# The last head's bias in attention: one more key tile of each head group takes it from an identity product on TensorE

### What is the reference?

```python
h = layernorm(x) * (1 + ca) + sa
xn = layernorm(h) * gamma + beta
tok_k, tok_q, tok_v = split(xn @ w_tok.T, 3)
attn = (tok_q . tok_k + pos_q . pos_k) / scale       # (8, 16, 512, 512)
rel = arange(S)[None, :] - arange(S)[:, None] + 256
attn = softmax(attn + bias_table[rel].transpose(2, 0, 1))
x = x + ga * (attn @ tok_v)
x = x + gb * ffn(layernorm(x) * (1 + cb) + sb)       # blockwise fp4 gate, up, down
```

### What was edited?

In each head group the second key tile (u % 4 = 1) joins the fourth in taking head 3's bias on PE. The second function counts DVE's adds of an outer head, for the semaphores; it follows the first. Everything else in the program stands as it was: DVE leaves out the add, PE issues the identity product ahead of the scores into the same bank, and ACT waits on PE and reads PSUM where it waited on DVE and read SBUF.

```diff
         def bias_on_pe(u, o):
-            return o == 1 and u % QT == QT - 1
+            return o == 1 and u % QT in (1, 3)
 
         def biases_on_dve(b, u, o):
             if o == 0:
                 return b * UNITS + u + 1
-            return b * (QT - 1) * NG + (QT - 1) * (u // QT) + min(u % QT + 1, QT - 1)
+            return b * 2 * NG + 2 * (u // QT) + (1, 1, 2, 2)[u % QT]
```

### What did one profiled run look like?

How to read it: one execution, slowest core, us unless ns; L and a number is a source line. 1 busy time by engine, 2 the same in 40 slices (tenths; PEclk the granted TensorE clock), 3 DMA queues, 4 the chain that set the end, 5 groups by cost and what they waited for, 6 DMA issues and landing times. The chain is left out here.

```text
span 972.6 us, 18186 instructions
## 1 busy us (share of the span) xinstructions
PE 798.7 (82%) x4020; PEld 348.4 (36%) x4020; DVE 864.1 (89%) x2114; ACT 646.5 (66%) x1219; POOL 767.7 (79%) x816
## 2 busy tenths in 40 slices
PE   3447889889879889879879889876798888888887
PEld 1223223323323323323323323222354555454554
DVE  3899979989888889889889989986999999999994
ACT  3442889989988989999989988855333333433332
POOL 2476679978878878979879977733789999999994
PEclk9876999999999999999999999989799999999999
DMA  8894212222222222222221222200211121211211
GB/s 299 282 257 156 62 45 67 78 71 66 77 71 66 77 71 66 77 72 64 79 79 56 67 70 65 82 12 6 71 39 44 65 59 38 65 59 38 65 34 49
DMA packets 58235, 76.90 MB, mean 79 GB/s; under 512 B 8168, under 2 KB 48752, under 8 KB 58176
## 3 DMA queue, kind: packets, MB, share of 16 engines
q1 hardware_dynamic: 53120, 63.74, 21.6%
q10 hardware_dynamic: 5056, 12.59, 3.5%
HBM read 58.08 MB, written 17.97 MB: 78 GB/s over the span
## 5 line engine op out<-in xcount | busy, mean ns | idle before, releaser
L1358 DVE CUSTOM_DVE_ANT_0 PS<-PS,arena 128x512 f32<-128x512 f32 x512 | 342.4, 708 | 2.7 <-PE PS L1732 2.2
L1732 PE MATMUL PS<-KS,QS 112*128 112x512 f16 x512 | 198.8, 396 | 47.6 <-DMA KS<-qk_d 26.8
L1067 ACT ACTIVATE PT<-PT 128x512 f32<-128x512 f32 (+1 forms) x288 | 206.4, 719 | 12.8 <-DVE PT L1384 11.5
L1384 DVE TENSOR_TENSOR PT<-PS,arena 128x512 f32<-128x512 f32 x224 | 153.4, 687 | 50.8 <-PE PS L1769 38.1
L1769 PE MATMUL PS<-QS,KS 114*128 114x512 f16 x512 | 166.5, 387 | 23.8 <-ACT PM L1075 10.6
L687 POOL TENSOR_TENSOR PT<-PT,arena 128x512 f32<-128x512 f32 x120 | 151.8, 1274 | 24.8 <-ACT PT L1075 24.6
L1786 PE MATMUL PS<-PT,Vc 128*32 128x512 f32 x768 | 139.0, 615 | 23.3 <-ACT OT L1064 13.4
L687 POOL TENSOR_TENSOR PM<-PM,arena 128x512 f32<-128x512 f32 x120 | 150.7, 1274 | 8.8 <-ACT PM L1075 8.8
L1863 PE MATMUL PS<-WGU,XnT 128*128 128x512 f16 (+1 forms) x576 | 123.9, 371 | 27.1 <-DVE arena L1565 25.0
L1732 PEld LDWEIGHTS PS<-KS,QS 112*128 112x128 f16 x512 | 49.7, 97 | 203.8 <-issue 94.6
L1901 PE MATMUL PS<-WDN,arena 128*128 128x256 f32 (+1 forms) x384 | 99.3, 388 | 3.3 <-ACT arena L1166 3.3
(11 more groups left out here) (167 smaller groups left out, 1513.6 us busy)
## 6 DMA issues: line engine op xcount, KB each, us to landing
qk_d<-QHL SPq DMA_DIRECT2D x32, 256.0 KB, 2.1
QS<-qk_d SPq DMA_DIRECT2D x64, 128.0 KB, 2.8
KS<-qk_d SPq DMA_DIRECT2D x64, 128.0 KB, 2.8
arena<-rows_h ACTq DMA_DIRECT2D x4, 1792.0 KB, 12.6
X<-x SPq DMA_DIRECT2D x8, 512.0 KB, 3.6
MODL<-mod_d SPq DMA_DIRECT2D x16, 256.0 KB, 3.6
wraw<-x SPq DMA_DIRECT2D x8, 512.0 KB, 3.6
x_d<-wraw SPq DMA_DIRECT2D x8, 512.0 KB, 2.9
```

The lines of the kernel that those rows point to most:

```text
L1067: nc.scalar.activation(p, p, ACT.Exp).then_inc(done, 1)
L1358: nc.vector.tensor_tensor_reduce(out=score_bank(N_S * g + t), in0=score_bank(N_S * g + t), in1=G[:, HG * g + t // QT, x0:x0 + S][:, ::-1], ...
L1384: nc.vector.tensor_tensor(PT[:, u % 2, o, :], psT[:, o, :], H32[:, HG * g + OUTER[o], y0:y0 + S][:, ::-1], ALU.add)\
L1732: nc.tensor.matmul(score_bank(N_S * g + t), QS[0:ROWS_S, h, P * qt:P * (qt + 1)], KS[0:ROWS_S, h, :], start=True, stop=True).then_inc(s_re ...
```

### How fast was the old version?

| what | before |
|---|---|
| time, median of 3 runs | 969.52 us (968.38 to 976.58) |
| profiled execution: time / span | 974.38 us / 972.6 us |
| busy in the span: PE / DVE / ACT / POOL | 798.7 / 864.1 / 646.5 / 767.7 us |
| busy in 375 to 440 us (attention): PE / DVE / ACT / POOL | 55.94 / 58.31 / 59.32 / 55.24 of 65 us |
| busy in 700 to 972 us (feed-forward): PE / DVE / ACT / POOL | 233.96 / 255.85 / 98.55 / 239.46 of 272 us |

### What did the forecast say?

The prediction took DVE to set most of the pace, ACT close behind; of at most 19.5 us leaving DVE it counted 40%, about 8 us, and nothing for ACT's PSUM read: 969.5 - 8 = 961.5 us, 8 in 10 between 952 and 974.

### What happened to the run time?

Change in run time: +1.8%.

| what | before | after |
|---|---|---|
| time, median of 4 runs | 968.98 us (968.38 to 976.58) | 989.82 us (986.27 to 991.03) |
| ratio after / before, 95% interval | | 1.018 [1.014, 1.0219] |
| profiled execution: time / span | 974.38 / 972.6 us | 991.03 / 989.2 us |

What follows compares the result with a forecast made beforehand.

Steps and rivals of the forecast that it cites:

- DVE sets most of the pace, ACT close behind: Attention stage: no engine alone at the limit; in 65 us DVE is busy 58.3 us, ACT 59.3; PE meets DVE at every score bank.
- At most 19.5 us leave DVE, of which 40%, 8 us, come off the time: Head 3's bias adds in each second key tile: 32 x 0.61 us leave DVE; 40% taken as gain, about 8 us.
- PE has room for 32 products of 1.02 us: PE in a batch: 9.1 us free against 4 x 1.02 = 4.1 us of new identity products.
- The way to the other side: Identity product delays ACT's middle-head copies; DVE's gain lost, a quarter of 32 x 1.02 us added: 978 us; over 1% slower 0.14.
- ACT's exponential from PSUM in place of SBUF, counted as nothing: ACT's exponential of the moved head reads PSUM instead of SBUF, one pass as before; counted as nothing.
- PE's wait for the key load: Waits for the query and key loads, 11.6 us in the kernel before, were expected to stay.

### Why was the prediction wrong?

The forecast was 8 us faster, 961.5 us, between 952 and 974; the kernel became 20.8 us slower, 989.82 us. Two terms of the forecast's sum failed: the gain on DVE, taken at 8 us, is about nothing, and a cost that the sum held at nothing, the wait of an instruction that the diff does not touch, came to 20.4 us of stall.

The main cause: one small DVE instruction, the product of mean and reciprocal deviation (128x4) that makes a layer norm's shift, began to wait for POOL. It lasted about 0.58 us in six places before and 3.98 us after, 6 x 3.4 = 20.4 us, against a loss of 20.8 us (968.98 to 989.82). With that instruction replaced by four that read one tensor and a per-partition scalar, the changed kernel took 969.98 us against 972.27 for the kernel before, timed again beside it; the same replacement in the kernel before changed nothing (972.48). Moving the instruction alone by one scan in the kernel before, with PE untouched, brought 4.02 us of stall at the same place and 983.98 us.

Step by step:

- *DVE sets most of the pace, ACT close behind.* Not borne out. Taking 32 adds off DVE without giving PE any product (that bias is left out), and with the stall taken away, left 971.24 us against 972.27. Cutting one of ACT's exponentials to one column in the same units (one key tile of four) left 972.71 against 971.76, cutting one of POOL's adds so 971.27 against 971.92.
- *At most 19.5 us leave DVE, of which 40%, 8 us, come off the time.* This is the step that failed for the gain. The size of an add was right (32 fewer, 0.61 us each from start to start), but the share that reaches the end is about nothing, not 40%. The batch kept its period: from that instruction in one batch to the same in the next 349.88 to 421.78 = 71.90 us in the kernel before, 345.79 to 417.66 = 71.87 us without adds and products. The 40% was a choice that no row stood behind. Busy shares of 55 to 59 of 65 us on four engines said only that each had little room, not that one of them set the pace.
- *PE has room for 32 products of 1.02 us.* Right in itself: with the products and without the stall the time is that of the kernel before, 969.98 us, and that without products is no lower, 971.24 us. The forecast took 65 us for about a batch; at 71.90 us PE's room in a batch is a little larger than the 9.1 us counted.
- *The way to the other side: the identity product on PE delays ACT's copies and costs a quarter of its length, 978 us.* The product does delay, but the cost came by another road. Behind it DVE waited 0.32 and 0.67 us for PE, so that the shift instruction came up 0.13 us after the start of a small subtraction on POOL (16x128); without the products it came 0.74 us ahead of it, as in the kernel before (0.52 us). Those tenths of a microsecond decided whether it waited for the rest of one POOL add or for a subtraction and three adds in a row.
- *ACT's exponential from PSUM in place of SBUF, counted as nothing.* Right: 0.59 us from PSUM in the changed kernel against 0.63 from SBUF.
- *What was left out: the step that failed for the loss.* The sum counted the instructions that the diff adds and removes, and nothing for an instruction whose place against another engine moves. Its busy time of 4.4 us in all kept it out of sight; it became 25.6 us.

That 20.4 and 20.8 us lie so close is in part luck: some of the stall took the place of other waits, and a lower TensorE clock came on top. PE's wait for the key load, which the forecast expected to stay, fell from 11.6 to 2.4 us (8.2 with the stall taken away). Against that, after each stall, in which PE was busy 1.24 to 1.30 of 4 us, PE ran the next 4 us at a granted clock of 0.57 to 0.60, mostly the lower level of 1.2 GHz. The batches show the two shares. In the kernel before, a batch took 71.90 and 71.92 us where the granted clock was 1.00, and 73.4 to 73.7 us in three batches where it fell for a stretch (0.98 on the mean). In the changed kernel it fell in all five batches so measured, and they took 75.0 to 75.6 us. With the instruction moved alone, one batch held the stall at a clock of 1.00 and took 73.33 us. By that one batch, an estimate, some 1.4 of the 3.4 us of a stall reach the end by themselves, and most of the rest of the loss goes with the lower clock behind it.

### What carries over to other kernels?

When work moves between engines, list the DVE instructions that read two tensors from SBUF and ask what POOL runs beside them; a small one can wait through a whole run of POOL adds, and here a move of 0.65 us decided it. With its second operand as a per-partition scalar the instruction was out of POOL's way here: 0.57 us in place of 3.98. And where four engines are 85 to 91% busy, test whether relief of the one reaches the end before counting a share of it: here relief of DVE, ACT or POOL in one unit of four moved the time by less than half a per cent.

### What did the runs show of the hardware?

- A DVE instruction with both inputs in SBUF waited for POOL, and its wait ended with POOL's adds to within 0.03 us (361.37 and 361.34 us; before the change 350.46 and 350.44). The Trainium skill, "SBUF — State Buffer", section "Who interferes with whom", says that such an instruction contends with a GpSimd instruction that reads SBUF, and that one with at most one SBUF input outside the two-port modes does not. The traces agree: DVE's adds of PSUM and SBUF kept 0.69 us beside POOL's adds, and the form with one tensor input and a per-partition scalar, one column at a time, took 0.57 us in all where the two-tensor form took 3.98.
- The wait is not for one instruction. In the changed kernel DVE's came up at 357.39 us, during a subtraction on POOL, and the three adds that began from 357.64 us on all went ahead of it; in the kernel before it got through at 350.46 us, ahead of the end of the subtraction that stands between POOL's adds. Why POOL's sequence lets DVE in at the one place and not at the other is not shown. The same page of the Trainium skill, section "SBUF: two separate sides", says that whichever starts first holds the shared ports for its whole instruction and the other fully blocks. In this trace the blocked DVE instruction lost also to three POOL adds that began after it.
- The profile books this wait as busy time: the busy time of this one line rose from 4.4 to 25.6 us, and DVE shows no idle time before it.
- TensorE's granted clock fell behind each of the six stalls, to 0.57 to 0.60 for 4 us, after 4 us in which PE was busy 1.24 to 1.30 us. With the stall taken away a batch stayed at 1.00 in four of five.
